# A slot-scheduled two-layer cross-attention kernel: the order of work within its slots is written anew

### What does this kernel compute?

```python
# layer 0
qh, kh, vh = heads(x @ Wq.T + bq), heads(ctx @ Wk.T + bk), heads(ctx @ Wv.T + bv)
attn = where(mask == 0, -1e9, einsum('bhqd,bhkd->bhqk', qh, kh) / sqrt(8))
y = merge(einsum('bhqk,bhkd->bhqd', softmax(attn), vh)) @ Wo.T + bo + x
x1 = (y - mean(y)) / sqrt(var(y) + 1e-5) * ln_gamma + ln_beta
# layer 1
q = heads(rmsnorm(x1, gamma_q) @ Wq1.T)
k, v = heads(rmsnorm(ctx, gamma_kv) @ Wk1.T), heads(rmsnorm(ctx, gamma_kv) @ Wv1.T)
s = einsum('bhqd,bhkd->bhqk', q, k) / sqrt(8)
w = where(abs(pos - idx) <= 1, square(relu(s)), 0)
out = x1 + merge(einsum('bhqk,bhkd->bhqd', w / maximum(w.sum(-1), 1e-6), v)) @ Wo1.T
```

### Which lines change?

Only the order in which the slots list their work changes; no instruction is added, removed or resized, and the lists of the tail stay. By engine, in a full group:

- GpSimd: `affine(G - 1)` moves from behind the second `sum_v` to ahead of it; `low_q(G + 2)` moves from slot 3 to the end of slot 2.
- TensorE: `scores_qk` and `scores_kq` change places in slots 1 and 6; the second `select_k` moves into slot 1; the third `select_v` moves ahead of `turn_tn`.
- ScalarE: `middle_q` moves from slot 0, ahead of `copy_pv`, to slot 1; `copy_x1T` goes ahead of the squares; half a `copy_kv` goes ahead of `middle_k`.
- VectorE: `moments` moves from slot 4, behind the maxima, to the end of slot 3; `reciprocal1` moves from slot 5, behind the maxima, to slot 4; the first two `product_v` go ahead of the maxima of slot 6; the last `product_v` goes behind the maxima of slot 7 and behind the last `onehots`.

```diff
--- before.py
+++ after.py
@@ -595,9 +595,9 @@
                         residual_k(G + 2)
                     if is_group(G):
                         low_kv(G, 0)
-                elif u == 3:
                     if 0 <= G < NG - 2:
                         low_q(G + 2)
+                elif u == 3:
                     if n == 3:
                         residual_kv(0, 1)
                     if G >= 1 and is_group(G):
@@ -622,11 +622,11 @@
                 elif u == 6:
                     if is_group(G - 2):
                         sum_v(2 * (G - 2))
+                    if is_group(G - 1):
+                        affine(G - 1)
                 elif u == 7:
                     if is_group(G - 2):
                         sum_v(2 * (G - 2) + 1)
-                    if is_group(G - 1):
-                        affine(G - 1)
                     if 0 <= 2 * G + 3 < NP:
                         max_terms(2 * G + 3)
                     if is_group(G - 1) and G - 1 < K:
@@ -926,8 +926,10 @@
                 elif u == 1:
                     if 0 <= 2 * G + 1 < NP:
                         max_rows(2 * G + 1)
+                    scores_qk(n + 2 * LEAD)
                     scores_kq(n)
-                    scores_qk(n + 2 * LEAD)
+                    if n == 1:
+                        project_kv(0, 1)
                     if n == FIRST + 1:
                         project_k(0)
                         first_masks(1)
@@ -939,14 +941,12 @@
                         to_tokens(2 * (G - 1) + 1)
                     if is_group(G - 2):
                         select_k(GROUP * (G - 2))
+                        select_k(GROUP * (G - 2) + 1)
                     if n == 1:
-                        project_kv(0, 1)
                         project_c0()
                 elif u == 2:
                     scores_kq(n)
                     scores_qk(n + 2 * LEAD)
-                    if is_group(G - 2):
-                        select_k(GROUP * (G - 2) + 1)
                     if 0 <= G < NG - 1:
                         project_v(G + 1, G)
                     if is_group(G - 1):
@@ -979,30 +979,31 @@
                 elif u == 6:
                     if is_group(G - 2):
                         select_v(GROUP * (G - 2) + 1)
+                    scores_kq(n)
+                    if n == FIRST + 6:
+                        project_q(1, -1)
                     scores_qk(n + 2 * LEAD)
-                    scores_kq(n)
+                    if is_group(G - 2):
+                        select_v(GROUP * (G - 2) + 2)
                     if is_group(G - 1):
                         turn_tn(G - 1)
                     if is_group(G - 2):
-                        select_v(GROUP * (G - 2) + 2)
                         select_v(GROUP * (G - 2) + 3)
                     if n == -2:
                         project_v(0, -1)
                     if n == 6:
                         keep_busy(16)
-                    if n == FIRST + 6:
-                        project_q(1, -1)
                 elif u == 7:
                     scores_kq(n)
-                    scores_qk(n + 2 * LEAD)
                     if n == FIRST + 7:
                         project_k(1)
-                    if is_group(G - 1):
-                        project_q1(G - 1)
+                    scores_qk(n + 2 * LEAD)
                     if n == -1:
                         project_kv(0, 0)
                     if n == 7:
                         keep_busy(32)
+                    if is_group(G - 1):
+                        project_q1(G - 1)
 
             for n in range(FIRST, END):
                 step(n)
@@ -1265,7 +1266,6 @@
                         high_k(1)
                     if 0 <= G < NG - 2:
                         high_q(G + 2)
-                        middle_q(G + 2)
                     if is_group(G - 1):
                         copy_pv(2 * G - 1)
                     if is_group(G - 3):
@@ -1273,18 +1273,20 @@
                     if 0 <= 2 * G + 1 < NP:
                         copy_max_rows(2 * G + 1)
                 elif u == 1:
-                    exps(n)
                     if n == FIRST + 1:
                         middle_q(0)
                     if n == FIRST + 9:
                         middle_k(1)
+                    if 0 <= G < NG - 2:
+                        middle_q(G + 2)
+                    exps(n)
                 elif u == 2:
                     if n == FIRST + 2:
                         high_k(0)
+                    if is_group(G):
+                        middle_kv(G, 0)
                     if n == -6:
                         scale_weights()
-                    if is_group(G):
-                        middle_kv(G, 0)
                     if 0 <= G < NG - 2:
                         high_k(G + 2)
                     exps(n)
@@ -1300,10 +1302,11 @@
                     exps(n)
                     if n == FIRST + 3:
                         middle_k(0)
+                    if 1 <= G < NG - 1:
+                        copy_kv(G + 1, 0, (0,))
                     if 0 <= G < NG - 2:
                         middle_k(G + 2)
                     if 1 <= G < NG - 1:
-                        copy_kv(G + 1, 0, (0,))
                         copy_kv(G + 1, 0, (1,))
                 elif u == 4:
                     exps(n)
@@ -1326,26 +1329,26 @@
                     if is_group(G - 1):
                         layer_norm(G - 1)
                 elif u == 6:
-                    exps(n)
-                    if G == 0:
-                        copy_kv(1, 1)
                     if n == FIRST + 6:
                         spread_masks(1)
                         high_q(1)
+                    exps(n)
+                    if is_group(G - 1):
+                        copy_x1T(G - 1)
+                    if G == 0:
+                        copy_kv(1, 1)
                     if -1 <= G < NG - 2:
                         square(G + 2, range(0, 2))
-                    if is_group(G - 1):
-                        copy_x1T(G - 1)
                     if n == -2:
                         copy_v(0)
                 elif u == 7:
                     exps(n)
+                    if n == FIRST + 7:
+                        middle_q(1)
                     if is_group(G - 1):
                         copy_q1(G - 1)
                     if -1 <= G < NG - 2:
                         square(G + 2, range(2, 4))
-                    if n == FIRST + 7:
-                        middle_q(1)
                     if n == -1:
                         copy_kv(0, 0)
 
@@ -1575,6 +1578,7 @@
                     maxima(n + 2 * LEAD)
                     if n == FIRST + 1:
                         keys(0)
+                        low_q(0)
                     if n == FIRST + 9:
                         low_k(1)
                     if 0 <= G < NG - 2:
@@ -1586,8 +1590,6 @@
                     if is_group(G - 2):
                         product_k(GROUP * (G - 2))
                         product_k(GROUP * (G - 2) + 1)
-                    if n == FIRST + 1:
-                        low_q(0)
                 elif u == 2:
                     if n == FIRST + 2:
                         residual_k(0)
@@ -1608,40 +1610,42 @@
                         layer0(G - 1)
                     if is_group(G - 2):
                         square_scores1(G - 2)
+                    if is_group(G - 1):
+                        moments(G - 1)
                 elif u == 4:
                     maxima(n + 2 * LEAD)
                     if is_group(G - 1):
-                        moments(G - 1)
                         aggregate(G - 1)
+                    if is_group(G - 2):
+                        reciprocal1(G - 2)
                 elif u == 5:
                     maxima(n + 2 * LEAD)
                     if n == -3:
                         clip_positions()
-                    if is_group(G - 2):
-                        reciprocal1(G - 2)
                     if is_group(G):
                         normalise(2 * G)
                 elif u == 6:
+                    if is_group(G - 2):
+                        product_v(GROUP * (G - 2))
+                        product_v(GROUP * (G - 2) + 1)
                     maxima(n + 2 * LEAD)
                     if n == FIRST + 6:
                         residual_q(1)
-                    if is_group(G - 2):
-                        product_v(GROUP * (G - 2))
-                        product_v(GROUP * (G - 2) + 1)
                     if is_group(G - 1):
                         onehots(G - 1, 0)
                 elif u == 7:
                     if n == FIRST + 7:
                         keys(1)
                         low_q(1)
+                    if is_group(G - 1):
+                        onehots(G - 1, 1)
                     if is_group(G - 2):
                         product_v(GROUP * (G - 2) + 2)
+                    maxima(n + 2 * LEAD)
+                    if is_group(G - 1):
+                        onehots(G - 1, 2)
```

(13 more changed lines are left out.)

### What does the profiler show before the change?

The page is one execution under the profiler, slowest core; times in us unless marked ns, Lnnn a source line. Parts: engine busy times, 40 slices in busy tenths (PEclk is TensorE's granted clock), DMA queues, the critical chain, the costliest instruction groups (busy, mean ns, idle before and its releaser), DMA issues.

```text
span 245.6 us, 8270 instructions
## 1 busy us (share of the span) xinstructions
PE 205.3 (84%) x3220; PEld 163.8 (67%) x3220; DVE 199.1 (81%) x339; ACT 179.8 (73%) x386; POOL 177.4 (72%) x258
## 2 busy tenths in 40 slices
PE   3713889899869997999799979997999799999663
PEld 1211657677656886698668866886788677888552
DVE  7689765648884999699969998799869987878982
ACT  3442589989976889878987998789768969586401
POOL 6998339258658655997599839994896389687672
PEclk9975599999976999999999999999999999999999
DMA  6499753553563265224643364416120110201003
GB/s 194 114 264 231 192 127 90 165 167 99 141 166 111 70 188 175 64 59 138 175 127 90 108 175 136 112 49 173 47 64 10 37 35 27 86 3 48 0 0 88
DMA packets 32741, 26.68 MB, mean 109 GB/s; under 512 B 3146, under 2 KB 30522, under 8 KB 32702
## 3 DMA queue, kind: packets, MB, share of 16 engines
q1 hardware_dynamic: 31110, 24.82, 36.6%
q10 hardware_dynamic: 1592, 1.32, 2.6%
HBM read 11.09 MB, written 2.12 MB: 54 GB/s over the span
## 4 chain that ended last, share of the span: by engine, by line
PE 34%; DVE 18%; ACT 16%; issue 15%; POOL 12%; DMA 3%; ACTq 1%; DVEq 0%; SPq 0%; POOLq 0%
DVE negm L1409 5%; ACT probs L1165 5%; PE ps_tok L803 5%; PE ps_l L857 3%; PE ps_prep L738 3%; DVE s L1506 3%; PE ps_prep L756 2%; PE ps_b L683 2%; PE ps_prep L821 2%; DVE prod L1447 2%; ACT kv L1149 2%; PE ps_a L705 2%; ACT kvf L1150 2%; DMA kst<-k 2%; POOL o L566 2%
## 5 line engine op out<-in xcount | busy, mean ns | idle before, releaser
L1409 DVE TENSOR_REDUCE negm<-ps_a 128x8 f32<-128x1024 f32 x60 | 73.0, 1217 | 13.5 <-PE ps_a L705 13.4
L1165 ACT ACTIVATE probs<-ps_b 128x1024 f32<-128x1024 f32 x64 | 65.0, 1015 | 8.2 <-PE ps_b L683 7.2
L705 PE MATMUL ps_a<-kst,qst 62*128 62x128 bf16 x480 | 24.6, 223 | 11.4 <-DMA kst<-k 6.9
L683 PE MATMUL ps_b<-qst,kst 64*128 64x128 bf16 x512 | 25.6, 220 | 3.2 <-ACT probs L1165 2.3
L705 PEld LDWEIGHTS ps_a<-kst,qst 62*128 62x128 bf16 x480 | 16.3, 97 | 14.5 <-issue 9.6
L857 PE MATMUL ps_l<-kv,onehot 128*128 128x128 bf16 x288 | 21.4, 219 | 4.6 <-DVE vpad L1436 2.1
L857 PEld LDWEIGHTS ps_l<-kv,onehot 128*128 128x128 bf16 x288 | 17.3, 98 | 8.1 <-issue 3.3
L683 PEld LDWEIGHTS ps_b<-qst,kst 64*128 64x128 bf16 x512 | 14.9, 94 | 11.0 <-issue 2.7
L515 POOL TENSOR_TENSOR kvf<-kvf,kv 128x512 f32<-128x512 f32 x16 | 18.2, 1159 | 1.3 <-ACT kvf L1150 1.3
L566 POOL TENSOR_TENSOR o<-prod 128x256 f32<-128x256 f32 x14 | 10.7, 767 | 11.5 <-DVE prod L1447 11.5
L519 POOL TENSOR_TENSOR kv<-kvf,kv 128x512 bf16<-128x512 f32 x16 | 18.5, 1161 | 0.2 <-ACT kv L1156 0.2
(11 more groups left out here) (201 smaller groups left out, 575.7 us busy)
## 6 DMA issues: line engine op xcount, KB each, us to landing
qst<-q SPq DMA_DIRECT2D x48, 128.0 KB, 2.4
kst<-k SPq DMA_DIRECT2D x38, 128.0 KB
xT<-in_xT_dram SPq DMA_DIRECT2D x8, 256.0 KB, 3.4
cT<-in_ctxT_dram SPq DMA_DIRECT2D x8, 256.0 KB, 3.1
cg<-in_ctx_dram SPq DMA_DIRECT2D x8, 256.0 KB, 4.4
xres<-in_x_dram SPq DMA_DIRECT2D x8, 256.0 KB, 4.5
out_dram<-outg SPq DMA_DIRECT2D x7, 256.0 KB, 2.9
kst<-k ACTq DMA_DIRECT2D x10, 128.0 KB
```

Source lines behind the costliest of these rows:

```text
L683: last = nc.tensor.matmul(ps_b[:, 512 * e + (t % 4) * P:512 * e + (t % 4 + 1) * P], kst[p][rows, t, at:at + S], qst[p][rows, t, at:at + S] ...
L705: last = nc.tensor.matmul(bank[:, 512 * e + (t % 4) * P:512 * e + (t % 4 + 1) * P], qst[p][rows, t, at:at + S], kst[p][rows, t, at:at + S] ...
L1165: act.activation(probs[b % 3][:, 1024 * c:1024 * (c + 1)], ps_b[:, :], ACT.Exp, scale=SCALE).then_inc(exp_ok, 1)
L1409: nc.vector.tensor_reduce(negm[j % 2][:, b % 2, :, 4 * c:4 * c + 4], max_bank(i)[:, :].rearrange("p (e t k) -> p e t k", e=2, t=4), AX.X, ...
```

### How long did it take before?

| | before |
|---|---|
| time, median of 3 runs | 247.32 us (245.33 to 247.56) |
| profiled execution, its time | 247.48 us |
| profiled execution, its span | 245.6 us |
| TensorE (PE) busy | 205.3 us (84%) |
| VectorE (DVE) busy | 199.1 us (81%) |
| ScalarE (ACT) busy | 179.8 us (73%) |
| GpSimd (POOL) busy | 177.4 us (72%) |
| mean granted TensorE clock | 0.956 of full |

### What was predicted before the run?

Waits of the engine setting the turn, VectorE, were the bound, with TensorE's 1.73 us free limiting gains. Squares 0.5 plus key selection 0.1 give 0.6 us a group, 3.0 us over five: 244.3 us, range 241.5 to 247.8.

### What happened to the run time?

Slower: a run takes 2.0% more time than it did.

| | before | after |
|---|---|---|
| time, median of 4 runs each | 246.97 us (245.33 to 247.56) | 251.64 us (250.25 to 253.24) |
| span of the profiled execution | 245.6 us | 248.4 us |
| TensorE / VectorE busy | 205.3 / 199.1 us | 206.0 / 202.4 us |
| ScalarE / GpSimd busy | 179.8 / 177.4 us | 178.6 / 177.3 us |

The changed kernel is slower: the ratio is 1.0198, with a 95% interval of 1.0157 to 1.0239. VectorE does the same instructions and is busy 3.3 us longer. That is the first thing to explain: an order of work should move waits, not durations.

What follows compares the result with a forecast made beforehand.

Steps and rivals of the forecast that it cites:

- The change removes no work and adds none.: Whole kernel: work stays the same, so only waits of the engine that sets the turn can be won; no size given.
- GpSimd's run is fed sooner, the squares end 0.5 us sooner: GpSimd, value sums to squares: two value products ahead of the maxima let the squares end near 128.4 us, 0.5 us sooner.
- The start: GpSimd's first value sums, after two value products: they can start about 1.1 us sooner, near 120.6 us.
- The step from the squares to the group: Full group: squares 0.5 us sooner, with perhaps 0.1 us from early key selection, make each group 0.6 us shorter.
- The tail after the loop is unchanged.: Work behind the loop: the change leaves it as it was, with no gain or loss counted.
- The strongest way to the other side: Late last value product delays second sums, squares and output turn 0.5 us a group: 249.8 us; slower by over 1%: 0.10.

### Why was the prediction wrong?

**The main cause.** The change moved VectorE's one-hot comparisons to where GpSimd is at work, and there a one-hot is held: it ends about 0.15 us after GpSimd's instruction does. The three of a group took 1.33 us before and 2.42 us after, and the two long ones stand ahead of a row-maxima reduction that TensorE waits for (1.14 us of wait instead of 0.33). A full group took 26.07 us instead of 25.50. Shown twice on the chip: the changed kernel took 251.64 us; with nothing altered but GpSimd's affine pair waiting until the second one-hot was done it took 247.66 us; with the three one-hots moved to where GpSimd is idle 245.25 us; the kernel before took 246.97 us. The first of these also shows that the place counts more than the length: the three one-hots still took 2.39 us, but the long one stood behind the maxima, TensorE's wait for these was gone, and the group took 25.45 us.

This is a rule of the Trainium skill as well: the page "SBUF — State Buffer", section "Who interferes with whom", has VectorE and GpSimd share a port pair as an exclusive lock, taken for a whole instruction by whichever comes first, and counts `tensor_scalar` in its fast modes among the VectorE instructions that need it. The trace agrees: one-hots of 0.34 us took 0.72 and 1.36 us beside GpSimd instructions of 0.73 and 1.33 us, and ended behind them.

**"The change removes no work and adds none."** This was the step that failed. It was right for the list of instructions and wrong for their durations. The prediction priced each row at the length it had in its old place. The kernel before already held the warning: the same comparison took 0.34 us when it started ahead of GpSimd's instruction and 0.51 and 0.48 us when it started in the middle of one. The prediction quoted none of these rows, and did not lay the moved affine pair over what VectorE would be doing from 120.6 to 124.9 us, though it had worked out both.

**"GpSimd's run is fed sooner, the squares end 0.5 us sooner", and the group with them.** This step failed too, and it accounts for the gain that did not come. The start held: in the kernel after GpSimd's sums follow the second product at once, and the affine pair runs from 120.57 to 123.24 us ahead of the last product, which starts at 123.83 us. But the held one-hots put that product off, and the squares, counted from the maxima of slot 0 one group earlier, ended at 29.23 us against 29.28, 0.05 us sooner. VectorE's wait for them fell from 1.27 to 0.74 us only because those maxima came later, and its wait ahead of the third key product grew from 0.20 to 0.57 us.

The step from the squares to the group was wrong by itself. In the kernel with the three one-hots moved, free of these collisions, the squares ended at 28.80 us, 0.48 us sooner, as forecast, and VectorE waited 0.84 us for them instead of 1.27; the group still took 25.45 us, 0.05 us less than before, not 0.6 us. With the last value product alone put back ahead of the maxima the squares ended at 27.99 us, 1.29 us sooner than before, VectorE waited no more for them, and the groups took 26.62 us or more. VectorE's longest wait did not set the turn. Waits moved instead from VectorE to TensorE, which is 93% busy with the three one-hots moved: it waited 0.92 us for the normalised tile before, and 1.16 us for the first value product there. That TensorE's fullness is what holds the group at 25.45 us is argued from these rows; no run took work off TensorE.

**"The tail after the loop is unchanged."** This held nearly. From the end of the last maxima of the loop the kernel before needed 45.8 us and the kernel after 46.3 us, and the last value product (0.55 us) now stands in that stretch. From the end of the last score block on it is 28.5 us in both.

**The strongest way to the other side.** It named a loss, to 249.8 us where 251.64 us was measured, by the wrong mechanism, the late last value product; that the figure lies near is luck. With that product put back to its old place alone the kernel took 254.65 us, slower than the change, so putting it off helps.

**What stays open.** The collision is worth about 0.6 us in each full group, by the 26.07 and 25.45 us; in four to five groups that is 2.5 to 3 us. Another 1.6 us of the profiled execution go with a fall of TensorE's clock in one group (last section). Against these stand 1.41 us by which that execution reached the first of the three full groups sooner, so the 4.7 us between the medians are not accounted for piece by piece. Two of the four runs had a mean granted clock of 0.936 where the profiled one had 0.959, and took 2.8 us longer; no trace of those was kept, so where their clock fell is not known. The 245.25 us are no proof that the new order is better in the full groups, which took 25.45 against 25.50 us: nearly all of the difference was there ahead of them, more than half of it in one group in which the kernel before had a slower clock.

### What carries over to other kernels?

Before moving a short VectorE instruction such as this comparison in bf16, lay GpSimd's timeline over its new place: here it cost its own time or the rest of GpSimd's instruction, whichever was longer, and spread durations of one shape in one trace (0.34 to 1.4 us here) are the sign. A value product that reads one input from PSUM was not held. Put such instructions where GpSimd waits for VectorE anyway, ahead of the instruction it waits for, or behind the one that others wait for. And before a shorter wait is counted as a gain, ask which engine waits instead: with the squares 0.48 us sooner the group was no shorter. When one engine's slot is put back in an experiment, put back the slot of the engine that was matched to it, or the run answers another question.

### What did the runs show of the hardware that was not expected?

A short shortage of TensorE work can be followed by a slower clock, and not every time. Windows of 2 us in the kernel after (the window and its length, the busy time of PE, PEld, DVE, ACT and POOL with the number of instructions, the granted clock, and DMA share and GB/s):

```profile
148.00:150.00 2.00, 0.53 (x13) 0.41 (x15) 2.00 (x5) 2.00 (x7) 1.28 (x1) 1.00 0.78 222
150.00:152.00 2.00, 2.00 (x10) 0.58 (x6) 1.59 (x2) 0.16 (x1) 1.39 (x2) 0.56 0.07 15
152.00:154.00 2.00, 2.00 (x41) 1.71 (x44) 0.98 (x2) 0.69 (x1) 1.92 (x5) 0.58 0.00 1
```

From 148 to 150 us TensorE was busy for 0.53 us, mostly because it waited 1.14 us for the maxima that the second one-hot had put off. In the next 4 us the granted clock was 0.56 and 0.58, much of it at the lower level of 1.2 GHz; the query projection took 2.06 us instead of 1.10, and the value products 2.65 instead of 1.96. Those two steps give the 1.6 us by which this group was longer. The same wait of 1.14 us stands at the end of the group before it, and there the clock did not fall; nor did it from 200 to 202 us, with TensorE busy for 0.39 us, or in the 6 us behind. In the kernel with GpSimd's affine pair held the same was seen at the end of the loop, where TensorE waited 0.76 us for maxima and 1.40 us for a value product:

```profile
196.00:198.00 2.00, 0.43 (x9) 0.23 (x8) 2.00 (x3) 1.37 (x2) 1.74 (x2) 1.00 0.01 3
198.00:200.00 2.00, 1.42 (x37) 1.45 (x41) 0.70 (x2) 0.25 (x1) 1.41 (x2) 0.78 0.00 0
200.00:202.00 2.00, 2.00 (x43) 1.62 (x34) 0.00 (x0) 0.20 (x1) 1.92 (x5) 0.50 0.03 8
```

The Trainium skill ("TensorE: Matmul & The Clock Gate", section "What's actually happening") calls the throttled state the default, which only activity releases; the rows agree in that each of these two falls follows a thin stretch. So in this kernel, whose TensorE is nearly full, a wait of about a microsecond was followed by a second price in some places and not in others; that the wait is what brings it on is not shown by an experiment of its own.
